# Attention in one tile shape, and two FFN pieces in a row per key step

**Trace summary.** One profiled execution on the slowest core, in us unless ns is written; L12 is line 12 of the kernel. 1 busy time (PEld: TensorE's weight loads), 2 busy tenths in 40 slices (PEclk: granted clock), 3 DMA queues, 4 the chain that ended last, 5 costly groups with the idle time before them and its releaser, 6 DMA issues.

```text
span 2517.1 us, 66734 instructions
## 1 busy us (share of the span) xinstructions
PE 2449.2 (97%) x29057; PEld 963.6 (38%) x29057; DVE 1342.0 (53%) x3059; ACT 2181.0 (87%) x2419; POOL 382.6 (15%) x375
## 2 busy tenths in 40 slices
PE   6899999999999999999999999999999999999995
PEld 4233333336633333334653333333564333333354
DVE  5344445557734445555774444444676444455576
ACT  5899999986499999997569999999657999999952
POOL 1200110003510020000440002000063000100053
PEclk9999999999999999999999999999999999999998
DMA  8100220006110030000610003000151001200001
GB/s 222 56 19 18 46 41 12 6 6 129 51 44 18 19 61 10 10 6 6 145 60 19 18 18 62 10 10 6 58 93 52 10 10 30 42 10 10 6 30 44
DMA packets 49677, 95.96 MB, mean 38 GB/s; under 512 B 7888, under 2 KB 32464, under 8 KB 48992
## 3 DMA queue, kind: packets, MB, share of 16 engines
q1 hardware_dynamic: 42880, 76.92, 11.2%
q0 software_dynamic: 6496, 14.69, 3.7%
HBM read 57.45 MB, written 34.08 MB: 36 GB/s over the span
## 4 chain that ended last, share of the span: by engine, by line
PE 92%; ACT 3%; DVE 2%; DMA 1%; POOL 1%; issue 1%; SPq 0%; DVEq 0%; ACTq 0%; POOLq 0%
PE slot L1492 37%; PE slot L1466 22%; PE slot L1252 17%; PE slot L1525 5%; PE slot L1541 5%; PE slot L1370 2%; ACT p_sb L744 1%; POOL p_sb L618 1%; PE slot L1379 1%; PE slot L1317 1%; PE slot L1361 1%; PE slot L1355 1%; PE slot L1334 1%; ACT area L759 1%; ACT p_sb L760 1%
## 5 line engine op out<-in xcount | busy, mean ns | idle before, releaser
L744 ACT ACTIVATE p_sb<-slot 128x1024 f32<-128x1024 f32 x2048 | 1902.2, 1029 | 61.6 <-PE slot L1466 61.6
L1492 PE MATMUL slot<-p_sb,v_sb 128*17 128x512 f32 x8192 | 1068.0, 595 | 6.4 <-ACT p_sb L744 6.0
L1466 PE MATMUL slot<-q_st,k_st 50*128 50x512 f16 x4096 | 621.5, 382 | 6.1 <-ACT p_sb L744 3.2
L1466 PEld LDWEIGHTS slot<-q_st,k_st 50*128 50x128 f16 x4096 | 117.1, 94 | 875.0 <-ACT p_sb L744 870.7
L923 DVE SCALAR_TENSOR_TENSOR second<-slot,second 128x256 f32<-128x256 f32 x64 | 27.2, 425 | 594.0 <-PE slot L1252 594.0
L1492 PEld LDWEIGHTS slot<-p_sb,v_sb 128*17 128x17 f32 x8192 | 181.7, 96 | 222.9 <-ACT p_sb L744 205.3
L911 DVE TENSOR_SCALAR hid_one<-slot,b_grown 128x256 f32<-128x256 f32 x256 | 123.9, 484 | 235.4 <-PE slot L1252 234.6
L1252 PE MATMUL slot<-w_parts,hid_parts 128*32 128x256 f16 x6144 | 214.9, 274 | 0.0
L1252 PE MATMUL slot<-xt_parts,w_parts 128*32 128x256 f16 x6144 | 214.8, 274 | 0.0
L1252 PEld LDWEIGHTS slot<-w_parts,hid_parts 128*32 128x32 f16 x6144 | 141.4, 96 | 110.0 <-issue 108.6
L1252 PEld LDWEIGHTS slot<-xt_parts,w_parts 128*32 128x32 f16 x6144 | 141.1, 96 | 110.3 <-issue 108.6
(11 more groups left out here) (117 smaller groups left out, 1734.9 us busy)
## 6 DMA issues: line engine op xcount, KB each, us to landing
part_dram<-p_sb SPq DMA_DIRECT2D x16, 1024.0 KB, 4.1
xn<-x SPq DMA_DIRECT2D x16, 512.0 KB, 4.9
second<-x SPq DMA_DIRECT2D x32, 256.0 KB, 3.1
ffn_dram<-second SPq DMA_DIRECT2D x32, 256.0 KB, 2.0
area<-ffn_dram SPq DMA_DIRECT2D x16, 512.0 KB, 5.3
out<-area SPq DMA_DIRECT2D x15, 512.0 KB, 3.3
k_st<-part_dram SPq DMA_DIRECT2D x24, 256.0 KB, 11.6
k_st<-part_dram POOLq DMA_DIRECT2D x48, 128.0 KB, 3.9
```

The lines of the kernel that those rows point to most:

```text
L744: act.activation(p_sb[:, n % 4, :], slot[n % 3][:, :], ACT.Exp, scale=0.25 / GROW ** 2).then_inc(exp_done, 1)
L1466: mm = pe.matmul(slot[at % 3][:, k * CHUNK:(k + 1) * CHUNK], k_st[rows_, pair, kt * P:(kt + 1) * P], q_st[rows_, pair, c_ * CHUNK:(c_ + 1) ...
L1492: mm = pe.matmul(o_bank[ROW * j:ROW * j + DK + 1, :], v_sb[:, a, kt, GH * g + j, :], p_sb[:, n % 4, (j % 2) * CHUNK:(j % 2 + 1) * CHUNK], ...
```

**Timings so far.**

| | before |
|---|---|
| median of 3 runs | 2521.16 us (2520.78 to 2521.24) |
| span of the profiled execution | 2517.1 us |
| TensorE matmuls busy | 2449.2 us (97%) |
| TensorE weight loads busy | 963.6 us (38%) |
| ScalarE busy | 2181.0 us (87%) |
| VectorE busy | 1342.0 us (53%) |
| GpSimd busy | 382.6 us (15%) |

**Reference program.**

```python
# x: (4, 2048, 256); xn = layernorm(x); 8 heads of 16 in each half of the features
def mha(xin, ...):                                    # twice: on xh and on the smoothed xsh
    scores = einsum('bshd,bthd->bhst', q, k) / sqrt(DK)
    a = softmax(scores, axis=-1)
    o = einsum('bhst,bthd->bshd', a, v).reshape(b, s, DH)
    return o @ wo.T + bo
x1 = layernorm(xh + mha(xh, ...)); x2 = layernorm(xsh + mha(xsh, ...))   # xs = holt(xn)
y = concatenate([x1, x2]); y_ff = relu(y @ w_ff1.T + b_ff1) @ w_ff2.T + b_ff2
attn = layernorm(y + y_ff)
ffn = relu(xn @ W1 + b1) @ W2 + b2                    # the second FFN: 256 -> 1024 -> 256
out = x + attn + ffn
```

**Change tried.** All matmuls of the attention loop (scores, values, projection, second FFN) become 64x32 tiles of the array, eight at a time: rows 0 to 63 work for one PSUM bank while rows 64 to 127 work for another. The values of 512 queries get two banks, one for each half of the keys, and VectorE adds the two where it read one bank before. The scores have two slots in place of three, and the exponentials six buffers in place of four; the scores run three tiles ahead. An FFN block is now built in two phases, in which the row halves swap their banks, and each piece waits until the piece before it has finished (`Turns`). Pieces are numbered in half key steps; both of a key step are issued behind the values and the second scores of it. High and low parts of an operand stream as one matmul of 512 columns into two halves of a bank, which VectorE adds.

```diff
+HIDDEN_AT, FIRST_HIDDEN_AT, PROJECTION_AT, BEFORE_PROJECTION = [0, 7, 14, 26], [5, 12, 19, 26], 21, 6
+OUT_AT, OUT_PIECES = 1, 3 * HB // 2
+RING, AHEAD = 6, 3
 NORM_UNITS, Y_UNITS = [3, 5, 7, 9], {11: 0, 13: 1, 15: 2}
-O_ROWS = [list(range(DK + 1)) + [DK] * (ROW - DK - 1), [DK] * DK + list(range(DK))]
+SUM_ROW, FIRST_COLUMN = [DK, DK - 1], [0, -DK]
 NEWTON = 3
 RSQRT_STEPS = 3 + 3 * NEWTON
...
+class Turns:
+
+
+    def __init__(self, eng, sem):
+        self.eng, self.sem, self.n = eng, sem, 0
+
+    def given(self, instruction):
+        self.n += 1
+        return instruction.then_inc(self.sem, 1)
+
+    def taken(self):
+        if self.n:
+            self.eng.wait_ge(self.sem, self.n)
+
+
...
-            o_bank, side = slot[3][:, 0:CHUNK], slot[3][:, CHUNK:]
+            ring = [p_sb[:, i, :] for i in range(4)] + [area[:, 0:SLOT], area[:, 3 * SLOT:4 * SLOT]]
+            o_banks, side = slot[2], slot[3]
...
-                        if n % 2 == 0:
-
-                            act.wait_ge(pv_done, UNITS2 * TILES * b + n // 2 + 1)
-                        act.activation(p_sb[:, n % 4, :], slot[n % 3][:, :], ACT.Exp, scale=0.25 / GROW ** 2).then_inc(exp_done, 1)
+                        if n % 2 == 0 and UNITS2 * TILES * b + n // 2 > 0:
+
+                            act.wait_ge(pv_done, UNITS2 * TILES * b + n // 2 + 3 - RING // 2)
+                        act.activation(ring[n % RING], slot[n % 2][:, :], ACT.Exp, scale=0.25 / GROW ** 2).then_inc(exp_done, 1)
...
-                    dve.stream_shuffle(o_sb[:, n % 2, :], o_bank, O_ROWS[n % 2]).then_inc(o_read, 1)
+                    dve.tensor_reduce(o_sb[:, n % 2, :], o_banks[:, :].rearrange("p (k n) -> p n k", k=2), AX.X, ALU.add).then_inc(o_read, 1)
...
+                def hidden_read(b, i, d):
+                    n = HB * (HALVES * b + i) + 2 * d
+                    dve.wait_ge(hid2_made, n + 2)
+                    for z in range(2):
+                        both = side[:, z * CHUNK:(z + 1) * CHUNK].rearrange("p (k n) -> p n k", k=2)
+                        dve.tensor_reduce(hid_one[:, z, :], both, AX.X, ALU.add).then_inc(hid2_read, 1)
+                    dve.wait_ge(hid2_read, n + 2)
...
+                turns = Turns(pe, side_turned)
+
+                def rows_of(r):
+                    return slice(HALF * r, HALF * (r + 1))
+
+                def projection_free(b, n):
                     m, i = CHUNKS2 * b + n // 2, (n + 1) // 2
 
                     pe.wait_ge(att_ready, m + 1)
@@ -1262,40 +1300,94 @@
                         pe.wait_ge(net2_read, HT * HALVES * (b + 1))
                     else:
                         pe.wait_ge(hid2_read, HB * (HALVES * b + i) + BEFORE_PROJECTION)
+
+                def out_projection(b, n):
+                    a, g, c_ = PAIRED_UNITS[n]
+                    projection_free(b, n)
                     for t in range(CT):
-                        mm = narrow(side[:, t * P:(t + 1) * P], att[:, t * P:(t + 1) * P], wo_pair[:, a, :], True, True)
+                        at = t // 2 * CHUNK + t % 2 * P
+                        mm = narrow(side[:, at:at + P], att[:, t * P:(t + 1) * P], wo_pair[:, a, :], True, True)
                     mm.then_inc(out_made, 1)
 
-                def second_hidden(b, i, k):
+                def projection_part(b, n, t, phase):
+
+                    a, g, c_ = PAIRED_UNITS[n]
+                    if t == 0 and phase == 0:
+                        projection_free(b, n)
+                    else:
+                        turns.taken()
+                    for r in range(2):
+                        z = r ^ phase
+                        tok = (2 * z + t) * P
+                        for j in range(P // ROW):
+                            mm = pe.matmul(side[ROW * j:ROW * (j + 1), z * CHUNK + t * P:z * CHUNK + (t + 1) * P],
+                                           att[rows_of(r), tok + ROW * j:tok + ROW * (j + 1)], wo_pair[rows_of(r), a, :],
+                                           start=(phase == 0 and t == 0), stop=(phase == 1), skip_group_check=True)
+                    if t == 1 and phase == 1:
+                        mm.then_inc(out_made, 1)
+                    else:
+                        turns.given(mm)
...
+                def hidden_free(b, i, d):
                     h = HALVES * b + i
-                    if k == BEFORE_PROJECTION and i > 0:
+                    if d == 0 and i == 0:
+                        pe.wait_ge(ff_read, CHUNKS * b + 2)
+                    elif d == 0:
+                        pe.wait_ge(net2_read, HT * h)
+                    elif 2 * d == BEFORE_PROJECTION and i > 0:
                         pe.wait_ge(out_read, CHUNKS2 * b + i)
-                    elif k > 0:
-                        pe.wait_ge(hid2_read, HB * h + k)
-                    elif i > 0:
-                        pe.wait_ge(net2_read, HT * h)
-                    bank = side[:, (k % 2) * HALF_TOK:(k % 2 + 1) * HALF_TOK]
+                    else:
+                        pe.wait_ge(hid2_read, HB * h + 2 * d)
+
+                def hidden_part(b, i, d, phase, pieces, last):
+
                     tok = slice(HALF_TOK * i, HALF_TOK * (i + 1))
-                    for n, (w, src) in enumerate(((w1_hi, xt_hi), (w1_hi, xt_lo), (w1_lo, xt_hi))):
-                        for f in range(2):
-                            mm = narrow(bank, w[:, f, k * P:(k + 1) * P], src[:, f, tok], n + f == 0, n == 2 and f == 1)
-                    mm.then_inc(hid2_made, 1)
-
-                def second_out_part(b, i, k):
+                    if phase == 0 and pieces[0] == (0, 0):
+                        hidden_free(b, i, d)
+                    else:
+                        turns.taken()
+                    for low, f in pieces:
+                        for r in range(2):
+                            z = r ^ phase
+                            for j in range(P // ROW):
+                                at = (2 * d + z) * P + ROW * j
+                                out_ = side[ROW * j:ROW * (j + 1), z * CHUNK:(z + 1) * CHUNK]
+                                if low:
+                                    mm = pe.matmul(out_[:, 0:HALF_TOK], w1_lo[rows_of(r), f, at:at + ROW], xt_hi[rows_of(r), f, tok],
+                                                   start=False, stop=(phase == 1), skip_group_check=True)
+                                else:
+                                    mm = pe.matmul(out_, w1_hi[rows_of(r), f, at:at + ROW], xt_parts[rows_of(r), :, f, tok],
+                                                   start=(f == 0 and phase == 0), stop=(phase == 1), skip_group_check=True)
+                    if phase == 1 and last:
+                        mm.then_inc(hid2_made, 2)
+                    else:
+                        turns.given(mm)
+
+                def second_out_part(b, i, phase, pieces, last):
+
                     h = HALVES * b + i
-                    t, first = k // 4, 2 * (k % 4)
-                    if k == 0:
+                    if phase == 0 and pieces[0] == (0, 0):
                         pe.wait_ge(hid2_read, HB * (h + 1))
-                    if k == 4:
-                        pe.wait_ge(net2_read, HT * h + 1)
-                    for m in (first, first + 1):
-                        if t == 0:
+                    else:
+                        turns.taken()
+                    for low, m in pieces:
+                        if phase == 0 and not low:
                             pe.wait_ge(hid2_ready, HB * h + m + 1)
-                        for n, (src, w) in enumerate(((hid_hi, w2_hi), (hid_hi, w2_lo), (hid_lo, w2_hi))):
-                            mm = narrow(side[:, t * D:(t + 1) * D], src[:, m, t * P:(t + 1) * P], w[:, m, :],
-                                        m == 0 and n == 0, m == HB - 1 and n == 2)
-                    if first == HB - 2:
-                        mm.then_inc(net2_made, 1)
+                        for r in range(2):
+                            z = r ^ phase
+                            for j in range(P // ROW):
+                                at = z * P + ROW * j
+                                out_ = side[ROW * j:ROW * (j + 1), z * CHUNK:(z + 1) * CHUNK]
+                                if low:
+                                    mm = pe.matmul(out_[:, 0:D], hid_lo[rows_of(r), m, at:at + ROW], w2_hi[rows_of(r), m, :],
+                                                   start=False, stop=(phase == 1), skip_group_check=True)
+                                else:
+                                    mm = pe.matmul(out_, hid_hi[rows_of(r), m, at:at + ROW], w2_parts[rows_of(r), :, m, :],
+                                                   start=(m == 0 and phase == 0), stop=(phase == 1), skip_group_check=True)
+                    if phase == 1 and last:
+                        mm.then_inc(net2_made, HT)
+                    else:
+                        turns.given(mm)
...
-                    def scores(unit, kt):
```

(174 more changed lines are left out.)

10 lines of the change are left out of this document (4 added, 6 removed).

**Predicted.** ScalarE's exponentials were taken to set the pace in attention; some 26 us lost in odd units against 25 us regained in even ones, plus a little for VectorE and batch ends, gave 2524 us, range 2498 to 2575 us.

**After the run.** Run time went up by 5.4%.

| | before | after |
|---|---|---|
| median | 2521.16 us | 2656.65 us (2655.01 to 2664.41) |
| span of the profiled execution | 2517.1 us | 2654.3 us |
| TensorE matmuls busy | 2449.2 us (97%) | 2423.9 us (91%) |
| TensorE matmul records | 29057 | 54529 |
| ScalarE busy | 2181.0 us (87%) | 2268.0 us (85%) |

The changed kernel is slower by 135 us by the medians. The ratio of the mean times is 1.0545, with a 95% interval of 1.053 to 1.0559; ratios further down are of mean times too.

A forecast was written before the change was run, and what follows sets the result against it.

The forecast's parts named there:

- 26 us forecast: Odd units: eleven loaded steps in a row exceed the covered lag by 0.7 us or more; 32 times 0.8 us lost.
- what sets the pace and what the tile shape gives: Attention loop: ScalarE needs 1.86 us per key step; one tile shape takes 0.10 us off scores and off values.
- the empty time before the second piece: Loaded key step: second piece waits for the first, TensorE empty 0.2 us, so 1.95 us against ScalarE's 1.86 us.
- about 0.3 us of lag is covered: Attention loop: two score slots instead of three still cover about 0.3 us of lag, so even units stay covered.
- the 25 us of gain: Even units: they get back the 25 us lost before; ceiling of the gain, a time near 2496 us.

**Why the prediction was wrong.**

**What it said.** 2524 us, a near tie, with 2498 to 2575 us as its range; the kernel took 2656.65 us, 81.65 us above that range. Slower had the largest chance, 0.45, but the sum gave a loss of only 3 us. A unit is 16 key steps of the attention; a key step is called loaded when two pieces of the second FFN stand in it.

**The main cause of the 135 us** is that each FFN piece waits until the matmuls of the piece before it have finished, and that two pieces now stand directly behind one another. With the waits taken away wherever the same row half goes on writing the same bank, and nothing else altered, the kernel took 2530.67 us: 126 of the 135 us came back. With these waits left in the odd units only it took 2591.3 us, and only the odd units were long (31.46 us against 29.50 us). That the two pieces stand back to back matters as much: with the first piece moved ahead of the values the same waits cost 11 us (2579.11 us with them, 2567.71 us without) instead of 126 us. Against the kernel before, odd units lost 60 us in all (26 us forecast), even units 64 us (a gain of 25 us forecast), and the stretches between batches 8 us.

**Right: what sets the pace and what the tile shape gives.** The prediction held that ScalarE sets the pace at 1.86 us per key step, and that one tile shape would bring scores from 0.54 to 0.44 us and values from 0.97 to 0.87 us, with 0.22 us for a piece. The trace after shows 0.22 us twice, 0.86 us and 0.22 us, and with the waits inside a phase taken away an odd unit takes 29.50 us, 1.84 us per step. Nearly twice as many matmul instructions (54529 records against 29057) cost nothing visible in the loaded step. The Trainium skill says under "TensorEngine Tiling (Array Packing)", section "Key Properties", that a change of tiling mode drains the engine. The trace agrees with it: 0.10 us fell away behind the scores and 0.11 us behind the values, though no run separates the drain from the other shapes of the tiles.

**Mis-sized: the empty time before the second piece.** It was estimated at 0.2 us and is 0.27 us: in the changed kernel the first piece starts at 250.78 and streams for 0.22 us, and the weight load of the second starts at 251.27. A matmul's drawn end lies 0.18 us behind its last column (0.40 - 0.22 us), and some 0.09 us go by before the waiting piece starts. The estimate had left 0.02 us for this hand-over. The 0.27 us make a loaded step 2.01 us instead of 1.95 us, and against 1.86 us the loss is 0.15 us per step where 0.09 us was forecast. The kind of cost was foreseen and its size was low by a quarter; as ScalarE's pace is subtracted from the sum, the loss per step grew by two thirds.

**Failed: about 0.3 us of lag is covered.** The prediction held that even with two score slots ScalarE would not feel the first 0.3 us by which TensorE falls behind. With the gain below, this step turned a loss into a tie. It led to even units with no loss at all and to only 0.7 to 0.8 us in an odd unit. In the runs next to nothing was covered: odd units lost 1.84 us against before and 1.97 us against the kernel that waits only where banks are swapped, which is about what 11 loaded steps give at 2.01 us in place of 1.84 us (29.50 / 16); the even units lost 2.26 us, though their loaded steps come three at a time at most. The timeline of an unloaded step, in the kernel that waits at a swap only, shows why:

```profile
250.66 0.41 PE L1560 MATMUL slot<-q_st,k_st 50*32 50x512 f16 x8 [0.35 <-ACT p_sb L765]
...
251.75 0.40 PE L1560 MATMUL slot<-q_st,k_st 50*32 50x512 f16 x8
252.22 3.89 ACT L765 ACTIVATE p_sb<-slot 128x1024 f32<-128x1024 f32 x4
```

The second scores end at 251.75 + 0.40 = 252.15, and the exponential on them starts at 252.22. Only 0.07 us lie between, even where ScalarE is not held back (its starts are 0.91 to 0.92 us apart here). These 0.07 us are no slack but the hand-over: an exponential for which ScalarE has stood idle starts 0.07 us behind its scores as well (256.76 + 0.40 to 257.23 in the timeline further down). The 0.3 us had rested on no row, and the 0.40 us that scores take to finish stood nowhere in the sum. With two slots and this order there is no room for a late second score. No run has these waits with three slots, so what a third one would cover stays open. Two runs show this from the other side: with 0.22 us of piece put between the first and the second scores, ahead of the values or behind them, the kernel that waits at a swap only took 2567.71 us and 2560.42 us instead of 2530.67 us.

**Failed: the 25 us of gain.** The prediction gave the even units back the time that they lost before. They did not get it: with waits at a swap only, an even unit still takes 30.65 us (30.48 us before) while an odd one takes 29.50 us. The start of an even unit in the timeline of that kernel:

```profile
254.33 0.41 PE L1560 MATMUL slot<-q_st,k_st 50*32 50x512 f16 x8 [0.34 <-ACT p_sb L765]
...
255.24 0.41 PE L1560 MATMUL slot<-q_st,k_st 50*32 50x512 f16 x8 [0.51 <-ACT p_sb L765]
255.47 1.04 PE L1577 MATMUL slot<-p_sb,v_sb 64*32 64x512 f32 x16
...
256.33 0.61 PE L1359 MATMUL slot<-xt_parts,w_parts 64*32 64x512 f16 x16
256.76 0.40 PE L1560 MATMUL slot<-q_st,k_st 50*32 50x512 f16 x8
...
257.23 1.02 ACT L765 ACTIVATE area<-slot 128x1024 f32<-128x1024 f32 x1 [0.20 <-PE slot L1560]
```

TensorE stands still for 0.51 us, since the first values of a unit come behind its second scores; then values and two pieces pile up ahead of the next scores, and ScalarE stands still for 0.20 us. In the kernel before, one exponential of every even unit started 1.49 us behind the one ahead and one 1.24 us, where 0.93 us is the mean, and none of an odd unit did. Those places are gone here, but near the start of every even unit one exponential now starts 1.36 us behind the one ahead (255.88 to 257.23; in an odd unit 1.19 us), and in most even units four more start 1.08 us behind. The old losses went and new ones came in their place. How the rest of the 1.15 us splits was not tested. Nor were the remaining 10 us over the kernel before taken apart by a run; by the reads of the value banks some 6 us of them lie in the even units and 4 us between the batches.

**What the banks demand.** The Trainium skill says under "TensorEngine Tiling (Array Packing)", section "Gotcha 1: PSUM Pressure", that different row tiles may not use one PSUM bank at the same time and that the program must see to that. That is the reason for a wait at the swap, where one half of the rows takes over the bank of the other; it is kept in every kernel here, and no run shows what happens without it. Inside a phase each half goes on writing its own bank, so that this is no reason for the waits there, and these were the cost.

**What to carry to other kernels.**

A wait of an engine for its own matmuls is not free even if nothing else stands in the way: here it costs 0.27 us behind 0.22 us of streaming. Put it only where two row halves change banks. Where it has to stand, other matmuls between the two make it cheap (11 us instead of 126 us here), but the new order can cost time of its own (37 us here). Where two engines hand two buffers to and fro, count the whole round with the time that the last matmul takes to finish and the hand-over, before any slack is put into a forecast; here nothing was left. And where busy times come from overlapping instructions, read the distance of their starts: here a loss showed as 87.5 us more busy time and only 42.8 us more waits. Rows of overlapping groups cannot be added for this.

**What the runs showed that was not expected.**

- A piece is streamed in 0.22 us, but one that waits for it starts 0.49 us behind its start (250.78 to 251.27). The drawn length of its matmuls is 0.40 us, and by that length about 0.09 us are left for the hand-over from TensorE to itself.
- 16 matmuls of 64x32 tiles with 256 columns each took as long as 8 with 512. In the timeline of the kernel that waits at a swap only, a piece of either kind is followed by the next work 0.21 to 0.22 us later, so that 0.21 us / 16 = 13 ns per matmul, weight load included, was no limit:

```profile
260.08 0.40 PE L1359 MATMUL slot<-xt_parts,w_parts 64*32 64x512 f16 x8
260.30 0.40 PE L1356 MATMUL slot<-xt_parts,w_parts 64*32 64x256 f16 x16
260.51 0.40 PE L1560 MATMUL slot<-q_st,k_st 50*32 50x512 f16 x8
```

- The same exponential had a mean of 1029 ns in the kernel before and in the changed one, and of 1069 and 1071 ns in the faster kernel that waits at a swap only. There the exponentials of an odd unit follow each other 0.90 us apart in a long row, and each lasts some 10 to 15 ns longer than the one before, from 1018 up to 1137 ns; a longer distance brings the length back. In the kernel before, a longer distance (0.96 or 0.99 us) came in every step. The mean of one says nothing of the pace.
- The order of the same work within a key step was worth 30 to 37 us, with no wait added or taken away.
